# Routing stage of a fused attention and expert layer: four pieces of work put elsewhere

**Trace summary.** The page is one execution under the profiler, slowest core; times in us unless marked ns, Lnnn a source line. Parts: engine busy times, 40 slices in busy tenths (PEclk is TensorE's granted clock), DMA queues, the critical chain, the costliest instruction groups (busy, mean ns, idle before and its releaser), DMA issues. The chain is left out here.

```text
span 640.6 us, 15145 instructions
## 1 busy us (share of the span) xinstructions
PE 553.7 (86%) x4019; PEld 356.1 (56%) x4063; DVE 486.1 (76%) x1532; ACT 396.6 (62%) x742; POOL 309.6 (48%) x532
## 2 busy tenths in 40 slices
PE   5685899999999898999998868899999999999910
PEld 3452444443444443444433745688888888888810
DVE  8997988888888888889854886887666666666627
ACT  3771677767677676766576886455555555555524
POOL 3000644655666464544454001666777777667310
PEclk9985999999999999999999998999999999999965
DMA  7284476524433342313223440111111111112158
GB/s 214 92 266 136 131 263 198 149 94 138 131 116 114 117 134 84 121 63 103 81 71 100 116 131 8 40 47 46 43 50 45 45 45 45 45 46 46 30 160 246
DMA packets 69656, 66.48 MB, mean 104 GB/s; under 512 B 9176, under 2 KB 58856, under 8 KB 69592
## 3 DMA queue, kind: packets, MB, share of 16 engines
q1 hardware_dynamic: 64320, 55.86, 28.4%
q0 software_dynamic: 4576, 9.38, 5.2%
q10 hardware_dynamic: 712, 0.66, 0.3%
HBM read 35.55 MB, written 30.18 MB: 103 GB/s over the span
## 5 line engine op out<-in xcount | busy, mean ns | idle before, releaser
L550 DVE CUSTOM_DVE_ANT_0 b_unused<-b_max_ps,above 128x512 bf16<-128x512 f32 (+2 forms) x384 | 182.1, 510 | 28.8 <-PE b_max_ps L608 18.9
L725 ACT ACTIVATE b_probs<-b_ab_ps 128x1024 f32<-128x1024 f32 x128 | 130.4, 1020 | 64.8 <-PE b_ab_ps L632 64.5
L772 POOL TENSOR_SCALAR_AFFINE_SELECT b_probs<-b_probs 128x256 f32<-128x256 f32 (+1 forms) x320 | 106.7, 361 | 110.5 <-ACT b_probs L725 102.5
L608 PE MATMUL b_max_ps<-k_own,q_pack 128*128 128x384 bf16 (+3 forms) x493 | 119.3, 306 | 15.9 <-DVE b_row_max L550 8.7
L608 PEld LDWEIGHTS b_max_ps<-k_own,q_pack 128*128 128x128 bf16 x512 | 42.7, 98 | 107.3 <-DVE b_row_max L550 83.8
L662 PE MATMUL b_o_ps<-b_probs,v_aug 128*32 128x512 f32 (+3 forms) x1024 | 94.8, 444 | 1.3 <-POOL b_probs L772 0.8
L1342 POOL DMA_INDIRECT y_rows<-d_y,dst x71 | 70.2, 988 | 47.3 <-DVE d_y L1518 40.5
L1504 DVE TENSOR_TENSOR d_g<-d_silu,d_ps 128x512 f32<-128x512 f32 x71 | 48.8, 687 | 42.5 <-ACT d_silu L1449 28.5
L1336 POOL DMA_INDIRECT h_ring<-h_rows,src x70 | 68.8, 983 | 22.6 <-issue 18.3
L632 PE MATMUL b_ab_ps<-q_pack,k_own 128*128 128x128 bf16 (+2 forms) x360 | 71.2, 303 | 7.2 <-DVE b_row_max L550 5.0
L1455 ACT ACTIVATE d_g_hi<-d_ps 128x512 fp32r<-128x512 f32 x71 | 42.4, 598 | 39.5 <-PE d_ps L1387 39.5
(11 more groups left out here) (229 smaller groups left out, 993.3 us busy)
## 6 DMA issues: line engine op xcount, KB each, us to landing
sums<-out_T SPq DMA_DIRECT2D x32, 256.0 KB, 2.1
q_pack<-q_rows SPq DMA_DIRECT2D x64, 98.0 KB
k_rows<-pieces SPq DMA_DIRECT2D x24, 256.0 KB, 3.2
q_rows<-pieces SPq DMA_DIRECT2D x24, 256.0 KB, 3.3
k_own<-k_rows SPq DMA_DIRECT2D x64, 96.0 KB
b_raw<-in_w_T SPq DMA_DIRECT2D x16, 256.0 KB, 3.8
scratch<-sums SPq DMA_DIRECT2D x9, 256.0 KB, 3.4
x<-in_x SPq DMA_DIRECT2D x4, 512.0 KB, 4.7
```

The lines of the kernel that those rows point to most:

```text
L550: last = nc.vector.tensor_tensor_reduce(unused[:, at, c:c + n], max_ps[at][:, c:c + n], above[:, L - n:L], 1.0, -LOWEST, ALU.add, ALU.max, ...
L608: last = nc.tensor.matmul(bank[:, c:c + 128 * (i + 1)], q_pack[:, gv, j // 2, i * 128:(i + 1) * 128], k_own[:, gv, j, 0:128 * (i + 1)], st ...
L725: nc.scalar.activation(probs[:, g % 2, j // 2, 1024 * (j % 2):1024 * (j % 2 + 1)], ab_ps[:, 1024 * (j % 2):1024 * (j % 2 + 1)], ACT.Exp, s ...
L772: nc.gpsimd.affine_select(out=p, in_=p, pattern=pattern, compare_op=ALU.is_ge, fill=0.0, base=0, channel_multiplier=-1).then_inc(masked, 1)
```

**Timings so far.**

| what | value |
|---|---|
| median of 3 runs | 642.0 us (641.33 to 642.24) |
| profiled execution | 642.33 us, its span 640.6 us |
| mean granted TensorE clock | 0.958 of full speed |
| PE busy over the span | 553.7 us (86%) |
| DVE busy over the span | 486.1 us (76%) |
| ACT busy over the span | 396.6 us (62%) |
| POOL busy over the span | 309.6 us (48%) |

**Task.**

```python
h = _layernorm(x, axis=-1) * (1 + ca) + sa
x = x + ga * _L0_attn_ref(h, L0_attn_W_qkv, L0_attn_b_qkv, L0_attn_W_out, L0_attn_b_out)
h = _layernorm(x, axis=-1) * (1 + cb) + sb
x = x + gb * _L0_ffn_ref(h, L0_ffn_gate_w, L0_ffn_w1, L0_ffn_w2, L0_ffn_w3)
...
logits = x @ gate_w.T
m, sel = jax.lax.top_k(logits, 2)
routing_weights = ...   # from m and logits
wte = jnp.zeros((T, E), x.dtype).at[jnp.arange(T)[:, None], selected].add(routing_weights)
for e in range(E):
    h = jax.nn.silu(x @ w1[e].T) * (x @ w3[e].T)
    out = out + wte[:, e:e + 1] * (h @ w2[e].T)
```

**Change tried.** SyncE waits until both reads of the last sums have landed (pv_in) and only then issues the four loads of the w2 weights. ScalarE writes the number table right after the first square root, not after the modulation of batch 6. The place table is written after six of the eight row copies, not after all. The stores of the last two copies count on a semaphore of their own (late_out): the second widening waits for the first six stores, the fourth for the last two, and the first for none. VectorE selects the experts of six batches and then of two, not of four and four.

```diff
--- before.py
+++ after.py
@@ -877,7 +877,7 @@
         h_done, trans_done = sem("h_done"), sem("trans_done")
         shift_done, norm_even, norm_odd = sem("shift_done"), sem("norm_even"), sem("norm_odd")
         back_done, totals_done, totals_copied = sem("back_done"), sem("totals_done"), sem("totals_copied")
-        h_out, src_done = sem("h_out"), sem("src_done")
+        h_out, late_out, src_done = sem("h_out"), sem("late_out"), sem("src_done")
         hT_done, gate_done, logits_done = sem("hT_done"), sem("gate_done"), sem("logits_done")
         diff_done, exp_done = sem("diff_done"), sem("exp_done")
         zeroed, chosen_done, within_done = sem("zeroed"), sem("chosen_done"), sem("within_done")
@@ -911,12 +911,14 @@
                 sp.wait_ge(keep["sums_out"][par], 16 * (NB * G // 2))
             sp.dma_start(den, heads[:, DK:2 * DK, :]).then_inc(pv_in, 16)
             sp.dma_start(pv, heads[:, 0:DK, :]).then_inc(pv_in, 16)
+            sp.wait_ge(pv_in, 32)
             for fb, w in enumerate(w2):
                 sp.dma_start(w[:, :, D:2 * D].bitcast(F32), io["w2_T"][:, :, fb, :].rearrange("e p c -> p e c")).then_inc(raw_in, 16)
             for b in range(NB):
                 sp.wait_ge(h_done, b + 1)
-                sp.dma_start(h_rows[:, TB * b:TB * (b + 1), :], h[:, TB * b:TB * (b + 1), :]).then_inc(h_out, 16)
-            sp.wait_ge(h_out, 16 * NB)
+                sp.dma_start(h_rows[:, TB * b:TB * (b + 1), :], h[:, TB * b:TB * (b + 1), :]).then_inc(h_out if b < NB - 2 else late_out, 16)
+            sp.wait_ge(h_out, 16 * (NB - 2))
+            sp.wait_ge(late_out, 32)
 
         @block.scalar
         def _(act):
@@ -943,6 +945,7 @@
                 last.then_inc(norm_even, 1)
 
             square_root(0, slice(0, TB * LAST))
+            nc.scalar.activation(number_wide, number[:, :, None].broadcast_to([128, 128, 16]), ACT.Copy).then_inc(wide_done, 1)
             normalize(0)
             normalize(2)
             for b in range(NB):
@@ -953,13 +956,17 @@
                     copy_logits(b - 1)
                 if b == 4:
                     square_root(1, LAST_TILES)
-                if b == 6:
-                    nc.scalar.activation(number_wide, number[:, :, None].broadcast_to([128, 128, 16]), ACT.Copy).then_inc(wide_done, 1)
             copy_logits(NB - 1)
-            for b in range(NB):
+            def copy_back(b):
                 act.wait_ge(back_done, b + 1)
                 nc.scalar.activation(h_all[:, L * b:L * (b + 1)], back_ps[b % 2][:], ACT.Copy).then_inc(h_done, 1)
+
+            for b in range(NB - 2):
+                copy_back(b)
             nc.scalar.activation(place_wide, number[:, 1:2 * NT + 1, None].broadcast_to([128, 2 * NT, NSP]), ACT.Copy).then_inc(wide_done, 1)
+            for b in range(NB - 2, NB):
+                copy_back(b)
+
             def widen(i):
                 nc.scalar.activation(hot[i][:, :, 0, :], tile_bf[:, GROUP * i:GROUP * (i + 1), None].broadcast_to([128, GROUP, NSP]),
                                      ACT.Copy).then_inc(tile_wide_done, 1)
@@ -968,13 +975,14 @@
                 act.wait_ge(hot_done, i + 1)
                 nc.scalar.activation(hot[i][:, :, 1, :], hot[i][:, :, 0, :], ACT.Copy, scale=partition).then_inc(by_part_done, 1)
 
-            act.wait_ge(h_out, 16 * NB)
             act.wait_ge(slots_done, 1)
             widen(0)
+            act.wait_ge(h_out, 16 * (NB - 2))
             widen(1)
             by_part(0)
             widen(2)
             by_part(1)
+            act.wait_ge(late_out, 32)
             widen(3)
             by_part(2)
             by_part(3)
@@ -998,7 +1006,8 @@
                 last = nc.gpsimd.affine_select(out=earlier[:, m, 0:NT * E], in_=earlier[:, m, 0:NT * E], pattern=[[1, NT * E]],
                                                compare_op=ALU.is_ge, fill=0.0, base=-128 * m - 1, channel_multiplier=-1)
             last.then_inc(zeroed, 1)
-            pool.wait_ge(h_out, 16 * NB)
+            pool.wait_ge(h_out, 16 * (NB - 2))
+            pool.wait_ge(late_out, 32)
             pool.wait_ge(src_done, 1)
             pool.indirect_dma_start(keep["h_ring"][:, 0, :], None, io["h_rows"],
                                     bass.IndirectOffsetOnAxis(ap=keep["src"][:, 0:1], axis=0)).then_inc(keep["h_in"][0], 16)
@@ -1173,13 +1182,13 @@
                 step(tt(hot[:, now, :], tmp[:, now, :], wide(pick[:, now], n_now), ALU.is_equal))
 
             chosen3 = chosen[:, 0:NT * E].rearrange("p (t e) -> p t e", e=E)
-            for half_no in range(2):
-                now = slice(half_no * NT // 2, (half_no + 1) * NT // 2)
-                dve.wait_ge(logits_done, (half_no + 1) * NB // 2)
+            for first_b, end_b in ((0, NB - 2), (NB - 2, NB)):
+                now = slice(TB * first_b, TB * end_b)
+                dve.wait_ge(logits_done, end_b)
                 first_of(one_hot[0], logits, top[0], now)
                 step(nc.vector.scalar_tensor_tensor(tmp2[:, now, :], one_hot[0][:, now, :], -3e38, logits[:, now, :], ALU.mult, ALU.add))
                 first_of(one_hot[1], tmp2, top[1], now)
-                if half_no == 0:
+                if first_b == 0:
                     dve.wait_ge(zeroed, 2)
                 step(tt(chosen3[:, now, :], one_hot[0][:, now, :], one_hot[1][:, now, :], ALU.add))
             nc.vector.engine_nop().then_inc(chosen_done, 1)
```

**Estimate beforehand.** It took VectorE as the routing stage's chain, whose barrier the experts inherit. Gains of 1.44 and 0.1 less a cost of 0.2 net 1.3 us; with 0.7 for the clock, -2.0 us: 640.0 us, range 638.8 to 641.4.

**Effect.** About level: a run takes 0.4% less time than it did.

The changed kernel took 638.83 us (median of 10, 638.08 to 639.77), the kernel before beside it 641.5 us (median of 10, 639.32 to 642.35). The ratio is 0.996, interval 0.9947 to 0.9974: 1.7 to 3.4 us less. The ratios of this document come with intervals of 95% and are not the quotients of the medians, from which they differ by up to about 0.001.

The account below looks back on a forecast made before the run.

Parts of the forecast that it names:

- The place table: Routing stage: written ahead of the last two row copies, it ends VectorE's wait for it, a gain of 1.44 us.
- The clock: TensorE before the inverse list's first quarter: shorter idle restores full clock, up to 1.5 us more, of which 0.7 counted.
- The new idle ahead of the gate products: TensorE waits for the later row copies: a new idle of 2 us at 373, which may lower the clock there.
- the loss feared from it: Low clock makes gate products and twelve fillers run past 384, delaying the first quarter; whole gain lost, time 642.2 us.
- The number table: ScalarE, mid routing stage: 1.90 us moved into a 1.76 us gap sticks out, delaying normalizations and transposes; cost 0.2 us.
- The selection: VectorE choosing experts: same twelve steps in either split; only a 0.1 us sliver before the second half can go.
- The weight loads behind the sums: Routing stage: removes at most a short wait that TensorE's order hides anyway; gain 0.

Follow-up runs that it names:

- second trace of the changed kernel: Trace from running the full change again, with no edit, beside the kernel before on another chip: 639.63 us against 640.78, ratio 0.9976.
- second comparison: The full change timed again, with no edit, beside the kernel before on another chip: 639.63 us against 640.78, ratio 0.9976 (0.9965 to 0.9988).

**Why the direction and size came out, and which steps did not.**

The main cause of the gain is that ScalarE writes the place table before the last two row copies and no longer after them, with a semaphore of its own for the last two stores, so that the first widening does not wait for these. VectorE had stood 1.44 us waiting for that table of 4.04 us. With this part alone put into the kernel before, the wait was gone and the kernel took 639.46 us against 641.01, ratio 0.9976 (0.9961 to 0.999). With all the other parts, the semaphore among them, and not this one the ratio was 0.9998 (0.998 to 1.0016). From the end of the selection to the end of the inverse list's last quarter, four traces with the table late took 19.53 to 21.06 us and four with it early 18.12 to 18.66. The early table costs little because ScalarE had stood idle for 2.16 us at that place, until TensorE had made the count of the chosen experts and the next transposes. The Trainium skill states in "ScalarE: Activation LUTs", section "What ACT_TABLE_LOAD costs", about 186 ns and 0.833 ns an element for an ACTIVATE with immediate scale and bias; that is an estimated 4.02 us for 4608 elements, and the trace agrees with 4.03 to 4.05.

VectorE's first one-hot does not read the place table. It reads the number table, and the program makes it wait for both tables on one semaphore (wide_done, 2); the place table is first read at 381.66 in the trace of before. A finer wait for VectorE alone would not have been enough, as an argument from the trace: VectorE's second step needs ScalarE's first widening, and this too stood behind the table, at 377.84. No run tried it.

Point by point:

- **The place table, forecast 1.44 us, was right.** With the full clock at the count and at the quarters, that span took 19.53 us with a late table (24 fillers, products whose result nobody reads, in place of twelve ahead of the first quarter) and 18.13 with an early one (seven fillers before the count), a difference of 1.40. In the first trace of the changed kernel only 0.96 of it was seen, because the clock was low at the count and VectorE waited 1.09 us for its sums and not 0.57.
- **The clock, forecast 0.7 us: the mechanism is in the traces, the size stays open.** TensorE's idle before the first quarter was to shrink from 3.84 to about 1.2 us and bring back the full clock. In the four traces with an early table it was 1.65 us, 1.45 us and twice gone, and every quarter ran at the full clock (1.18 to 1.23 us each). What this is worth differs from one execution to the next. In the trace that the forecast was made from, the clock stayed low over the first two quarters and the last began 1.5 us late; two other traces with the same idle had it low for the first quarter alone. Against the 19.53 us with the idle filled, the three gave 1.53, 0.28 and 0.17 us, 0.66 on the mean of three. The timed comparison with the idle filled came out at 1.0001 (0.9987 to 1.0016), which allows 0.8 us at most. Of the 2.49 us between the first two traces 1.53 came from the clock, and 1.25 of before's delay was that execution's own.
- **The new idle ahead of the gate products, forecast at 2 us, came, and the loss feared from it did not.** TensorE waits there for the late row copies before its sixteen fp32 products. In the second trace of the changed kernel the idle was 1.74 us and these products took 3.66 us instead of 2.05, yet the first quarter began at 381.26, right behind its factor. With the place table alone the idle was 2.40 us, the products took 3.05 us, and the first quarter began about 0.7 us late but the last one in time. With seven fillers before the count the idle was 1.72 us and the products kept their 2.05 us. The loss of the whole gain did not occur in any trace.
- **The low clock at the count was not foreseen.** Freed of the number table, ScalarE modulates the last batch 0.76 us earlier (364.14, before 364.90), TensorE finishes its transposes earlier, and its idle before the count grows from 1.04 to 1.70 us. In one trace the low clock followed and cost 0.5 us (the first one-hot began 6.10 us after the selection; with seven fillers in that idle, and also in the second trace of the changed kernel without them, 5.56); in two others, with 1.71 and 1.70 us idle, it did not follow.
- **The number table, forecast to cost 0.2 us, cost nothing.** The forecast set 1.90 us against a gap of 1.76, which is 0.14 by its own rows, and began the table at the end of the square root (347.79). It began at 347.69 and ended at 349.58, since successive instructions of ScalarE overlap a little in the records; the normalizations began at 349.55 as before.
- **The selection, forecast 0.1 us, came out, but not surely by its split.** It ended at 370.98 instead of 371.07. The twelve steps of both parts took 7.7 us together in either split; what shrank is the gap between the parts, from 0.14 to 0.03 us. The second part waits for the last batch's logits, and these were ready 0.75 us earlier (366.37, before 367.12) for the earlier modulation, so the number table's move alone may have closed the gap. No run separates the two.
- **The weight loads behind the sums: nothing, as forecast.** In the first trace of the changed kernel VectorE even waited 1.59 us for the sums instead of 0.66, since their reads were issued 1.24 us later (348.83, before 347.59), and the residual began at 358.65 instead of 358.64: TensorE's order sets it.

The predicted time of 640.0 us stands above the measured 638.83, which lies only 0.03 us inside the lower end of its range. It was counted from 642.0 us for the kernel before, which measured 641.5 beside the changed one; from there the same gain would have given 639.5. The forecast gain of 2.0 us lies between the two comparisons, 0.996 (2.6 us) and 0.9976 (1.5 us). Their intervals share 0.9965 to 0.9974, 1.7 to 2.2 us. The traces by parts give 1.4 for the place table, 0.1 for the selection and 0.2 to 1.5 for the clock, so that the sum came out near 2.0 shows the first term and not the share of the clock in it. That the first comparison came out larger is not explained further: the times of the kernel before spread over 4.5 us from one execution to the next (639.11 to 643.58), 3.0 us of it at the same mean clock of 0.963, and the traces do not show where the slower of these lose it. Open too is a low clock at the start of the experts, which all three traces with the full change had and one of the five others: it cost 1.0 to 2.2 us there, while the place table alone, whose trace did not have it, was timed at the same ratio of 0.9976.

**What to carry to other kernels.**

When an engine writes a constant table while another waits for work that comes later, look whether the table stands behind work that only the next stage needs; moving it ahead of that work costs the later consumer little if it has slack, here fillers of 2.75 us, and if the semaphores let the next work go ahead of the delayed one. Before a low clock in one trace is put into the sum, take a second trace of the same kernel: the wait of 1.44 us came out at 1.43 again, the clock's delay of 1.53 us came out at 0.28. A gain on an engine that leads nothing, like the earlier modulation here, can lengthen an idle elsewhere and risk the clock there.

**What was not expected of the hardware.**

The same program showed the low clock in different places from one execution to the next. Idles of 1.70 to 1.71 us before the count were followed by it in one of three traces; the idle of 3.84 us before the first quarter in all three that had it, but for 2.1 us and part of the fillers behind it in two and for about 6 us in the third. An idle of 2.45 us at the start of the experts left the eight fillers at 1.89 us in four traces and at 3.01 to 3.56 in four, and the first transpose of the experts began 1.72 us after the start of the fillers in the former and 2.80 to 3.37 us in the latter. From the start of the fillers to the first read of the experts' results it took 215.6 to 215.8 us in the former and 216.8 to 217.7 in the latter. All three traces with the full change (one of them with fillers before the count) were of the latter kind, one of the five others was. So part of what the routing phase gains can be given back there. The timed executions hint that the change makes a low clock more frequent somewhere: their mean granted clock was 0.960 or less in 10 of 22 with the full change, in 11 of 50 of the kernel before, and in none of the 10 with seven fillers before the count. In the second comparison the six such executions of the changed kernel took 640.2 us on the mean and the six others 638.9. Where the clock was low in them is not shown, and the hint is not proof.

The Trainium skill says in "TensorE: Matmul & The Clock Gate", section "What's actually happening", that the activity is watched by a window that runs freely and does not start with the kernel. That fits traces of one kernel that differ in nothing else, and no run here shows it directly.
